# The statistics of the second batch in another order at the join, and one accumulating DMA for two duos

### What is the reference?

```python
# group norm: 32 groups of 6 channels, per batch item
g = v.reshape(B, H, W, 32, 6)
m = mean(g, axis=(1, 2, 4)); s = var(g, axis=(1, 2, 4))
y = (g - m) / sqrt(s + 1e-5)
# windowed ratio: box sums of width 5 along W and 20 along C, zero padded
s5  = box_sum(y, axis=2, w=5)
num = box_sum(s5 * s5, axis=3, w=20)
d   = box_sum(box_sum(y * y, axis=2, w=5), axis=3, w=20)
norm = c0[:, None] * c1[None, :]      # how many real elements each window has
out = x + nan_to_num(num / (d * norm), nan=1.0)
```

### What does the change do?

At the join it changes the order in three engines' programs. TensorE does N of duo 30 before U of duo 32, then the averages, and moves S of duo 32 behind D of duo 31. VectorE spreads the mean behind the first term of duo 29, but takes the deviations and sums of squares after that duo's ratio; the group variance is folded ahead of the scaling of the bands, and the spreading of the scale moves behind the first term of duo 31. ScalarE's squares and roots follow. Small results move from free columns of the bank N to those of S.

For the output of the second batch, one accumulating DMA adds the ratios of two duos, from a ring of four ratios in place of three, and the store of a step waits for that DMA's own semaphore instead of a later term of VectorE. The ring takes four slots of x in place of three.

```diff
 XC2_SLOT, S2_SLOT, LATE_SLOTS = HALF, HALF + 2, 2
 SUM_SLOT, MORE_SLOT = HALF + 4, RAW + HALF
-RING_SLOT, RING_SLOTS = MORE_SLOT + 1, 3
+XC_SLOT, XC_SLOTS = MORE_SLOT + 1, 2
+RATIO_SLOT, RATIO_SLOTS = XC_SLOT + XC_SLOTS, 2
...
 SQUARE_AHEAD = 3
 CENTRE_AHEAD = 4
 SWAPPED = RAW_DUOS - BOX_AHEAD
-XC_RINGS, RATIO_RINGS = (2, 3), (2, 3)
+XC_RINGS, RATIO_RINGS = (2, 3), (2, 4)
+ADD_RING = RATIO_RINGS[1] // STEP_DUOS
 U_RING, Q_RING = 2, 2
 LATE_RING = LATE_SLOTS * STEP_DUOS
...
             return 1 if summed(n) else DUO
-        def added_at(n):
-            return 16 * ((n - DUOS) // RATIO_RINGS[1] + 1)
+        def added_of(n):
+            return added[(n - DUOS) // STEP_DUOS % ADD_RING]
         def wait_added(eng, n):
-            eng.wait_ge(added[(n - DUOS) % RATIO_RINGS[1]], added_at(n))
+
+            step = (n - DUOS) // STEP_DUOS
+            eng.wait_ge(added_of(n), 16 * (step // ADD_RING + 1))
         def x_rows(n, duos=1):
...
                 if t >= 2:
                     sp.wait_ge(stored[t % 2], 16 * (t // 2))
                 if accumulated(n):
-
-                    later = n + STEP_DUOS - 1 + RATIO_RINGS[1]
-                    if in_tail(later):
-                        sp.wait_ge(tail_t_ready, 2 * nth_pair(later, 0) - 1)
-                    else:
-                        sp.wait_ge(t1_ready, later + 1)
+                    wait_added(sp, n)
                 else:
                     sp.wait_ge(out_ready, n + STEP_DUOS)
                 sp.dma_start(dram_rows(out, n, STEP_DUOS), x_rows(n, STEP_DUOS)).then_inc(stored[t % 2], 16)
...
                 m = n - XC_RINGS[b]
                 if m < b * DUOS:
                     if n == DUOS:
-                        for i in range(RING_SLOTS):
-                            t = RING_SLOT + i - RAW
+                        for i in range(XC_SLOTS):
+                            t = XC_SLOT + i - RAW
                             pool.wait_ge(stored[t % 2], 16 * (t // 2 + 1))
                 elif is_raw(m):
                     pool.wait_ge(u_ready, m + 1)
...
                                                 pairs(ratio_of(n))[:, i, :], ALU.add)\
                           .then_inc(out_ready if n < LAST else tail_ready[0], 1)
                     return
+                if accumulated(n) and n % STEP_DUOS == 0:
+                    return
                 pool.wait_ge(ratio_ready, n + 1)
                 if accumulated(n):
-                    pool.dma_start(x_flat(n), ratio_of(n), accum_op=ALU.add).then_inc(added[(n - DUOS) % RATIO_RINGS[1]], 16)
+                    ring = late_ratio[:, (n - 1) % RATIO_RINGS[1]:n % RATIO_RINGS[1] + 1, :].rearrange("p n d -> p (n d)")
+                    rows = x_rows(n - 1, STEP_DUOS).rearrange("p r c -> p (r c)")
+                    pool.dma_start(rows, ring, accum_op=ALU.add).then_inc(added_of(n), 16)
                     return
                 nc.gpsimd.tensor_tensor(x_flat(n), x_flat(n), ratio_of(n), ALU.add)\
                   .then_inc(out_ready, 1)
...
                 else:
                     take_root(n)
                     square_root(n)
+                if n == VAR_AT + 1:
+                    square_box(n - 1 + BOX_AHEAD)
+                    act.wait_ge(group_var_ready, 1)
+                    nc.scalar.activation(root_ps, dev_sum[:, :], ACT.Abs_reciprocal_sqrt)
+                    nc.scalar.activation(mean_sum[:, :], dev_sum[:, :], ACT.Abs_reciprocal_sqrt).then_inc(root_ready, 1)
                 if n + BOX_AHEAD < TOTAL:
                     keep_u(n + BOX_AHEAD)
+                if n == MEAN_AT:
+                    square_box(n + BOX_AHEAD)
                 if n + SQUARE_AHEAD < TOTAL:
                     square_xc(n + SQUARE_AHEAD)
                 if summed(n + SQUARE_AHEAD):
                     square_line(n + SQUARE_AHEAD)
-                square_box(n + BOX_AHEAD)
-                if n == VAR_AT:
-                    act.wait_ge(group_var_ready, 1)
-                    nc.scalar.activation(root_ps, dev_sum[:, :], ACT.Abs_reciprocal_sqrt)
-                    nc.scalar.activation(mean_sum[:, :], dev_sum[:, :], ACT.Abs_reciprocal_sqrt).then_inc(root_ready, 1)
+                if n not in (MEAN_AT, VAR_AT):
+                    square_box(n + BOX_AHEAD)
             store_last_pair(act, 1, last_stored)
...
                     pe.wait_ge(t1_ready, SWAPPED)
                 else:
                     pe.wait_ge(s2_ready, n)
+                if n == VAR_AT + BOX_AHEAD:
+                    pe.wait_ge(group_var_ready, 1)
                 if n == VAR_AT + BOX_AHEAD + 1:
-                    pe.wait_ge(scale_ready, 1)
+                    pe.wait_ge(root_refined, 1)
                 box5(S, xc_of(n), b5).then_inc(s_ready, 1)
             def box_u(n):
...
                     pe.wait_ge(ratio_ready, n)
                 else:
                     pe.wait_ge(edges_ready, 2)
-                if n == VAR_AT:
-                    average_squares(1)
                 box20(n_bank(n), s2_of(n), batch(n), DUO, tail_n_ready if in_tail(n) else None).then_inc(n_ready, 1)
             def average_block(j):
...
                 if n == 0 or n == DUOS:
                     pe.wait_ge(b20_ready, batch(n) + 1)
                 sum_d(n)
+                if n == VAR_AT:
+                    sum_n(n)
+                    box_u(n + BOX_AHEAD)
+                    pe.wait_ge(s2_ready, n + BOX_AHEAD)
+                    average_squares(1).then_inc(late_var_in_psum, 1)
+                    continue
+                if n == VAR_AT + 1:
+                    box_s(n + BOX_AHEAD - 1)
                 if n + BOX_AHEAD < TOTAL:
                     box_u(n + BOX_AHEAD)
                 sum_n(n)
...
                 dve.wait_ge(late_mean_in_psum, 1)
                 dve.wait_ge(xc_ready, DUOS)
                 spread_mean(1)
+
+            def deviate_late():
+
                 deviate(1, late_dev[:, :, :])
                 link(deviate(1, dev[1]))
                 squares = nc.vector.tensor_tensor(late_dev[:, :, :], late_dev[:, :, :], dev[1], ALU.mult)
                 squares.then_inc(dev_used, 1)
+                dve.wait_ge(s2_ready, MEAN_AT + BOX_AHEAD + 1)
                 sum_m2(1)
                 dve.wait_ge(dev_used, 1)
                 sum_squares(1, late_dev[:, :, :])
...
             def scale_late_bands():
+                dve.wait_ge(late_var_in_psum, 1)
                 link(fold_variance(1))
+                fold_group_variance()
                 for j in range(CHUNKS):
                     cols = slice(SPAN_AT[j], SPAN_AT[j + 1])
                     ins = nc.vector.tensor_scalar(b20[:, cols], b20[:, cols], inv_var[:, j:j + 1], None, ALU.mult)
                 ins.then_inc(b20_ready, 1)
-                fold_group_variance()
             def fold_group_variance():
...
                 link(nc.vector.tensor_tensor(newton_ps, root_ps, dev_sum[:, :], ALU.mult))
                 link(nc.vector.tensor_tensor(newton_ps, newton_ps, root, ALU.mult))
                 link(nc.vector.tensor_scalar(newton_ps, newton_ps, -0.5, 1.5, ALU.mult, ALU.add))
-                link(nc.vector.tensor_tensor(root, newton_ps, root, ALU.mult))
+                ins = nc.vector.tensor_tensor(root, newton_ps, root, ALU.mult)
+                ins.then_inc(root_refined, 1)
+                dve.wait_ge(root_refined, 1)
                 dve.wait_ge(stored[0], 16 * (HALF // 2 + 1))
                 for r in range(PAIR):
                     ins = nc.vector.tensor_copy(scale_c[:, r * C:(r + 1) * C].rearrange("p (g c) -> p g c", g=GROUPS),
...
                 if summed(n + 2):
                     sum_windows(n + 2)
                 dve.wait_ge(q_ready, n + 1)
+                if n == DUOS:
+                    for t in range(RATIO_SLOT - RAW, RATIO_SLOT - RAW + RATIO_SLOTS):
+                        dve.wait_ge(stored[t % 2], 16 * (t // 2 + 1))
                 if ratio_prev(n) is not None:
                     wait_kept(ratio_prev(n))
                 t1 = pairs(ratio_of(n))
...
             dve.wait_ge(raw_kept, RAW_DUOS)
             mend_edges(STEP_DUOS, RAW_DUOS - STEP_DUOS)
+            behind_t1 = {MEAN_AT: spread_late, VAR_AT + 1: spread_scale}
             unmeasured = [(j, g) for j in range(len(LATE_SETS)) for g in range(GROUPS)]
             for n in range(TOTAL - TAIL):
                 if n == JOIN_AT:
...
                     more = n < SWAPPED and n % SET_MORE == 0
                     arrived = arrived[:(SET_DUO if n < SWAPPED else SET_LATE_DUO)[j] + more]
                     unmeasured = unmeasured[len(arrived):]
-                quotient(n, arrived, behind_t1=spread_late if n == MEAN_AT else None,
+                quotient(n, arrived, behind_t1=behind_t1.get(n),
                          before_ratio=scale_late_bands if n == VAR_AT else None)
-                if n == VAR_AT:
-                    spread_scale()
+                if n == MEAN_AT:
+                    deviate_late()
             for n in range(TOTAL - TAIL, TOTAL):
```

(23 more changed lines are left out.)

### What does the profiler show before the change?

The page is one execution under the profiler, slowest core; times in us unless marked ns, Lnnn a source line. Parts: engine busy times, 40 slices in busy tenths (PEclk is TensorE's granted clock), DMA queues, the critical chain, the costliest instruction groups (busy, mean ns, idle before and its releaser), DMA issues.

```text
span 360.5 us, 7730 instructions
## 1 busy us (share of the span) xinstructions
PE 344.9 (96%) x2810; PEld 334.1 (93%) x2810; DVE 316.6 (88%) x663; ACT 271.3 (75%) x407; POOL 269.7 (75%) x217
## 2 busy tenths in 40 slices
PE   3999989999999999999999999999999999999992
PEld 3999979999999999999998999999999999999992
DVE  1999985666899999899997999999999999999985
ACT  1555548989899999988966777777787777777762
POOL 5000037687888888888858899999999999999953
PEclk9999999999999999999999999999999999999998
DMA  8999500279888996222222054777677676777648
GB/s 240 327 328 327 179 2 0 90 225 279 278 283 274 283 283 201 90 87 89 87 89 68 22 133 88 176 175 165 163 164 168 154 159 153 155 163 169 163 119 262
DMA packets 70581, 61.84 MB, mean 172 GB/s; under 512 B 1424, under 2 KB 66960, under 8 KB 70544
## 3 DMA queue, kind: packets, MB, share of 16 engines
q1 hardware_dynamic: 66240, 50.14, 44.8%
q0 software_dynamic: 4032, 11.01, 17.2%
q10 hardware_dynamic: 272, 0.20, 0.2%
HBM read 25.17 MB, written 25.17 MB: 140 GB/s over the span
## 4 chain that ended last, share of the span: by engine, by line
PE 76%; ACT 5%; DVE 2%; issue 1%; POOL 1%; POOLq 0%; DVEq 0%; ACTq 0%
PE N L701 24%; PE U L692 17%; PE S L692 13%; PE D L701 12%; PE D L757 5%; PE S L701 5%; ACT xs L606 2%; ACT xc L570 1%; ACT q L624 1%; ACT u L587 1%; POOL xs L478 1%; DVE ratio L858 0%; POOLq L102 0%; ACT b_r L658 0%; DVE xs L1006 0%
## 5 line engine op out<-in xcount | busy, mean ns | idle before, releaser
L692 PE MATMUL S<-b,xs 128*128 128x128 f32 x564 | 72.2, 279 | 5.8 <-DMA xs<-x 5.8
L486 POOL TENSOR_TENSOR xs<-xs,ratio 128x768 f32<-128x768 f32 x32 | 58.4, 1824 | 25.7 <-DVE ratio L995 25.7
L692 PEld LDWEIGHTS S<-b,xs 128*128 128x128 f32 x564 | 68.2, 194 | 6.1 <-issue 5.7
L470 POOL TENSOR_TENSOR xs<-xs,mean_c 128x768 f32<-128x768 f32 x31 | 64.7, 2086 | 0.0
L987 DVE SCALAR_TENSOR_TENSOR N<-N,q 128x768 f32<-128x768 f32 x62 | 59.4, 958 | 2.8 <-PE N L701 2.2
L470 POOL TENSOR_TENSOR xc<-xs,mean_c 128x768 f32<-128x768 f32 x31 | 56.8, 1832 | 2.2 <-PE U L692 2.2
L624 ACT ACTIVATE q<-D 128x768 f32<-128x768 f32 x48 | 38.9, 810 | 24.0 <-PE D L757 13.7
L630 ACT ACTIVATE q<-q 128x768 f32<-128x768 f32 x62 | 52.3, 844 | 2.0
L701 PE MATMUL N<-b_r,xs 128*128 128x138 f32 (+2 forms) x384 | 52.4, 285 | 0.3 <-DVE ratio L995 0.2
L701 PE MATMUL N<-b,xs 128*128 128x138 f32 x372 | 50.0, 283 | 0.0
L701 PEld LDWEIGHTS N<-b_r,xs 128*128 128x128 f32 x384 | 48.4, 190 | 0.9 <-issue 0.7
(11 more groups left out here) (119 smaller groups left out, 658.9 us busy)
## 6 DMA issues: line engine op xcount, KB each, us to landing
out<-xs SPq DMA_DIRECT2D x30, 768.0 KB, 5.0
xs<-x SPq DMA_DIRECT2D x18, 768.0 KB, 5.4
xs<-x SPq DMA_DIRECT2D x7, 1536.0 KB, 15.0
xs<-xs POOLq DMA_DIRECT2D x28, 384.0 KB, 4.1
out<-xs SPq DMA_DIRECT2D x2, 384.0 KB, 4.8
out<-xs SPq DMA_DIRECT2D x3, 192.0 KB, 3.7
out<-xs ACTq DMA_DIRECT2D x1, 192.0 KB, 3.4
```

Source lines behind the costliest of these rows:

```text
L470: nc.gpsimd.tensor_tensor(pairs(xc_of(n)), pairs(x_flat(n)), mean, ALU.subtract)\
L486: nc.gpsimd.tensor_tensor(x_flat(n), x_flat(n), ratio_of(n), ALU.add)\
L692: mm = nc.tensor.matmul(bank[:, i, chunk], rows[:, at:at + 128], weights[:, :], start=True, stop=True)
```

### How long did it take before?

| | |
|---|---|
| time, median of 3 (lowest, highest) | 362.52 us (362.28, 362.77) |
| profiled execution: its time, its span | 362.92 us, 360.5 us |
| TensorE busy over the span | 344.9 us (96%) |
| VectorE, ScalarE, GpSimd busy over the span | 316.6, 271.3, 269.7 us |
| 190 to 200 us (join): TensorE, VectorE, GpSimd busy | 9.40, 7.90, 7.41 of 10 us |
| 260 to 280 us (second batch): TensorE, VectorE, GpSimd busy | 20.00, 18.91, 19.43 of 20 us |
| 350 to 360 us (tail): TensorE, VectorE, GpSimd busy | 3.92, 6.32, 4.14 of 10 us |

### What happened to the run time?

The kernel now needs 0.54% less time.

The changed kernel takes 360.62 us (median of 6 runs, 360.55 to 361.19) where the kernel before took 362.40 us beside it (6 runs); the ratio is 0.9946, 95% interval 0.9932 to 0.9961. It is faster, by half a per cent.

What follows compares the result with a forecast made beforehand. TensorE was taken as the bound, with only its idle time removable. About 1.1 us back at the join, none in the steady part and 0 to 0.2 from the earlier store gave 361.3 us, 8 in 10 between 360.5 and 362.3.

Steps and rivals of the forecast that it cites:

- The join gives back about 1.1 us: At the join, D sum of duo 30 to that of duo 32: 13.42 us holding 12.22 of content; about 1.1 back.
- the ratio of duo 29: At the join on VectorE: with the deviations behind it, ends near 191.1 instead of 193.49, before N can start at 191.29.
- the box S of duo 32: At the join on TensorE: follows D of duo 31 near 196.6, when the group variances should just be ready.
- The two waits that it named: At the old join, within 1.20 us idle or stretched: U of duo 32 for its second half, TensorE for duo 29's ratio.
- No gain in the steady part of the second batch: Middle of the second batch: TensorE is busy 20.00 of 20 us, so gains of other engines or transfers do not count.
- The strongest way to the other side: Second batch: larger DMA lands after 11 us, VectorE waits some 0.15 us over 14 steps, time 363.5; slower given 0.07.
- The landing: Joined accumulating DMA in the second batch: estimated to land in 6 to 8 us, twice the 4.1 of a 384 KB one.
- The earlier last store is worth 0 to 0.2 us: In the tail: the last accumulated store starts some 3 us earlier, worth 0 to 0.2 us.
- the premise that only idle time of TensorE can be taken away: Second batch: only idle time of TensorE, at the join or in the tail, can be taken away.

### Why was the prediction right about the join and wrong about the size of the tail?

Faster was right, and 360.62 us lies at the low edge of the forecast range of 360.5 to 362.3. But the forecast was 361.3 us, a gain of 1.2, and the gain was 1.8 us by the medians (360.62 beside 362.40) and 1.95 by the ratio of 0.9946. **The main cause of the measured outcome is two separate gains: 1.1 us at the join, from the new order, and 0.7 to 0.8 us behind the last store, because the store of the last accumulated step waits for its own add and leaves 10.6 us ahead of the last store in place of 5.9.** With the new order alone the kernel took 361.55 us against 362.65 (ratio 0.9969); with only the stores' wait changed, 362.03 (0.9980); with the DMA part complete but the old order, 361.81 (0.9978).

- *The join gives back about 1.1 us: right in mechanism, and in size partly by luck.* The prediction laid TensorE's pieces end to end (12.22 us) against the 13.42 us that the trace showed; they now take 12.26. Its times along the way held too: the ratio of duo 29 was forecast to end near 191.1 and ended at 191.05, the box S of duo 32 was forecast to follow near 196.6 and started at 196.57, just behind the group variances (195.95 + 0.19 = 196.14). The two waits that it named were 0.96 us of the old trace: 0.40 in U of duo 32, now gone, and a gap of 0.56 in which TensorE waited for the ratio of duo 29, of which 0.17 is still idle ahead of N of duo 30. Two more gains were not named. The averages, counted as 1.06 us of content, now take 0.82; and S of duo 33, which in the old order waited for the copies that spread the scale, now waits for an earlier result and took 1.34 us in the three kernels with the new order, where it had taken 1.53 to 1.54 in the three with the old one. Against them, N of duo 30 and D of duo 31 together take 0.23 us longer than before. So the sum came out at the right size with terms that it did not have. Which piece of the new order is worth how much in the time was not tried one by one.
- *No gain in the steady part of the second batch: right.* TensorE was busy 20.00 of 20 us there before and after, and the stretch from the first D of that batch to the last store's issue is 153.33 and 153.32 us. Half the DMA issues on GpSimd (its busy time fell from 269.7 to 258.2 us) bought nothing there, as it does not set the pace: with the stores' wait changed alone the kernel took 362.03 us, and with the joined DMA as well 361.81, a difference within both intervals.
- *The strongest way to the other side, that the larger DMA lands too late for the ring: did not happen.* The landing was put at 6 to 8 us and measured 5.8, well inside the 11 us that the ring leaves; VectorE shows no wait for it.
- *The earlier last store is worth 0 to 0.2 us: this is the step that failed.* The earlier store was named, but the term of the sum was mis-sized, and nothing was given for its worth: it measured 0.7 to 0.8 us. The shift was too small as well: some 3 us were forecast, and against the last store it was 4.7 (it left at 344.74 in place of 350.69, but the last store also left 1.2 us earlier). With it failed the premise that only idle time of TensorE can be taken away: TensorE was done before 354 us, and this gain lies behind the last store's issue at 356.59, in the transfers. What was overlooked is the queue behind that store. In the old order 768 KB left at 350.69, two stores of 384 KB and the rest of the output came right behind, and the transfers ran at about 320 GB/s without a pause until the last had moved; the last store, whose issue sets the end, took 3.91 us from issue to the end of the span. After the change the transfers had drained and it took 3.05 us. Putting that one store's wait back in the changed kernel brought the pauseless stretch and 3.83 us back, at 361.44 us. In all, the traces with the backlog show 3.30, 3.83 and 3.91 us behind the last issue, those without it 3.05, 3.10 and 3.11. The rows for this term were in the trace before: landing times of 3.7 and 3.4 us for the small stores of the tail, and a DMA share of 1.02 to 1.05 in each microsecond from 355 to 359 us. The last store paid for the bytes ahead of it, and the prediction had no term for them.

The Trainium skill bears on this: "DMA: Bandwidth & Descriptors", section "Issuing engines are not separate DMA queues", says that transfers issued by ScalarE, SyncE or GpSimd run on the same 16 DMA engines and interleave. The trace agrees: the last pair's store on ScalarE's own queue, issued at 356.58 us beside the one on SyncE's queue, landed in 3.4 us with the backlog there and in 2.6 us without; in the six kernels measured it took 2.9 to 3.4 us with a backlog and 2.6 without.

### What carries over to other kernels?

Look at the transfers in the last 10 us by themselves: if they are busy without a pause up to the end, a store that could have left earlier may be on the path, and one that waits for a convenient later event instead of the one it needs can cost nearly as much as a gap in the busiest engine (0.7 us here for the changed wait, beside 1.1 at the join). It need not give back all that it moves: 768 KB are 2.5 us at 320 GB/s by an estimate from these rows, and 0.7 to 0.8 came back. At a join, list the pieces of the engine that sets the pace end to end and compare with the trace; the difference (1.2 us of 13.42 here) is about what a new order can win. Fewer issues on an engine with slack won no more than some 0.2 us here, though they took 11.5 us off its busy time.

### What was not expected of the hardware?

An accumulating DMA of twice the size cost GpSimd the same time to issue: 0.89 us (median of 14) for 768 KB and 0.88 us (of 28) for 384 KB, and it landed in 5.8 us in place of 4.1.

With the backlog SyncE's own issues took longer: the two stores of 384 KB took it 2.46 and 0.56 us to issue and the next two, of 192 KB, 0.98 and 1.11, where the kernel after shows 0.57 once and 0.37 for the other three. The last store was not held up by it in these traces: it left when its last sum was ready.

Small VectorE instructions took 1.7 and 3.1 times as long while GpSimd was at work. The two copies that spread the scale took 1.34 us in the kernel before and 0.43 us after; the scaling of the bands went the other way, 0.70 us before and 1.19 us after. The timelines of VectorE and GpSimd, first before, with TensorE's weight load for S of duo 33, then after:

```profile
197.48 0.70 DVE L912 TENSOR_SCALAR b<-b,inv_var 128x138 f32<-128x138 f32 x3
...
199.45 1.81 POOL L486 TENSOR_TENSOR xs<-xs,ratio 128x768 f32<-128x768 f32 x1 [2.28 <-DVE ratio L995]
...
200.20 1.34 DVE L931 COPY xs<-mean_sum 128x192 f32<-128x192 f32 x2
...
201.66 1.41 PEld L692 LDWEIGHTS S<-b,xs 128*128 128x128 f32 x12
```

```profile
194.93 1.83 POOL L472 TENSOR_TENSOR xs<-xs,mean_c 128x768 f32<-128x768 f32 x1
...
196.06 1.19 DVE L936 TENSOR_SCALAR b<-b,inv_var 128x138 f32<-128x138 f32 x3
...
200.19 0.43 DVE L956 COPY xs<-mean_sum 128x192 f32<-128x192 f32 x2
```

Each slow one began while a GpSimd instruction was running (199.45 to 201.26, and 194.93 to 196.76); each fast one had GpSimd idle. The Trainium skill, "SBUF — State Buffer", section "SBUF: two separate sides", says that VectorE and GpSimd share one pair of ports as an exclusive lock: a GpSimd instruction, or one of VectorE that is in a mode using two ports or has two SBUF inputs, holds it for the whole instruction. The timelines agree with that; no run here tried it by itself. The slow copies of the kernel before were on the path: S of duo 33 waited for them by the program, they ended at 201.54, its weights came at 201.66, and it took 1.53 us in place of 1.34. The new order has that wait on an earlier result.
